# A recurrent gated layer on one core: feed-forward weights loaded third, one statistics batch for the last eight sequences, twelve table loads instead of fourteen

**Trace summary.** How to read it: one execution, slowest core, us unless ns; L and a number is a source line. 1 busy time by engine, 2 the same in 40 slices (tenths; PEclk the granted TensorE clock), 3 DMA queues, 4 the chain that set the end, 5 groups by cost and what they waited for, 6 DMA issues and landing times.

```text
span 116.7 us, 1669 instructions
## 1 busy us (share of the span) xinstructions
PE 107.5 (92%) x403; PEld 59.1 (51%) x403; DVE 105.6 (91%) x171; ACT 101.7 (87%) x176; POOL 100.8 (86%) x110
## 2 busy tenths in 40 slices
PE   4947999979999999999999999999999999999970
PEld 4934435535455546445473544755545554545550
DVE  0539999999999999999998999999999899999891
ACT  4049899999999999999999999999998999899700
POOL 2189978999999999798999999999999999997800
PEclk9999999999999999999999999999999999999996
DMA  2869960000002000200022100021111021020047
GB/s 70 244 199 404 386 248 0 0 6 3 6 0 90 0 0 0 90 0 0 18 77 90 65 25 0 0 89 43 53 41 54 0 90 72 18 90 0 0 184 265
DMA packets 6024, 8.81 MB, mean 76 GB/s; under 512 B 1536, under 2 KB 1920, under 8 KB 6016
## 3 DMA queue, kind: packets, MB, share of 16 engines
q1 hardware_dynamic: 5040, 8.72, 20.7%
q10 hardware_dynamic: 976, 0.00, 0.5%
HBM read 4.53 MB, written 4.19 MB: 75 GB/s over the span
## 4 chain that ended last, share of the span: by engine, by line
PE 74%; ACT 12%; DVE 3%; DMA 3%; POOL 3%; issue 1%; DVEq 1%; ACTq 0%; POOLq 0%
PE taken_ps L1020 32%; PE turned_ps L1001 11%; PE so_ps L1076 10%; PE v_ps L1048 10%; PE num_ps L1062 5%; PE so_ps L1082 5%; ACT xn L764 5%; DMA x_all<-in_L_attn_inputs_dram 3%; ACT L747 2%; POOL rstd L316 2%; ACT k L792 2%; ACT recept L799 2%; DVE x_all L553 2%; PE turned_ps L1076 1%; DVE gate L548 1%
## 5 line engine op out<-in xcount | busy, mean ns | idle before, releaser
L1020 PE MATMUL taken_ps<-xnT,wrkv_sb 128*128 128x512 f32 x64 | 31.8, 597 | 0.3 <-ACT k L792 0.3
L764 ACT ACTIVATE xn<-x_all,shift,rstd 128x128 f32<-128x128 f32 x48 | 20.1, 497 | 5.7 <-POOL shift L336 5.7
L384 POOL TENSOR_TENSOR mixed<-mixed,den 128x1024 f32<-128x1024 f32 (+1 forms) x10 | 19.3, 1934 | 2.0 <-ACT den L817 1.2
L527 DVE TENSOR_TENSOR_SCAN num_ps<-own_ps,kv 128x512 f32<-128x512 f32 x16 | 19.4, 1215 | 0.0
L378 POOL TENSOR_TENSOR den<-den,gk 128x1024 f32<-128x1024 f32 (+1 forms) x10 | 19.2, 1930 | 0.1
L517 DVE TENSOR_TENSOR_SCAN den<-own_ps,k 128x512 f32<-128x512 f32 x16 | 19.1, 1207 | 0.0
L747 ACT ACT_TABLE_LOAD x14 | 18.0, 1283 | 0.9 <-PEq L1243 0.7
L481 DVE BATCH_NORM_STATS2 stats<-x_all 128x6 f32<-128x256 f32 x32 | 11.7, 417 | 6.2 <-DMA x_all<-in_L_attn_inputs_dram 6.2
L1048 PE MATMUL v_ps<-xnT,wrkv_sb 128*128 128x512 f32 x32 | 16.4, 595 | 0.0
L1020 PE MATMUL taken_ps<-xdT,wdT 128*128 128x512 f32 x32 | 16.2, 599 | 0.1
L355 POOL TENSOR_TENSOR q<-xn,inv_scale 128x1024 fp8e4<-128x1024 f32 (+1 forms) x10 | 15.7, 1571 | 0.4 <-DVE inv_scale L500 0.4
(11 more groups left out here) (73 smaller groups left out, 188.2 us busy)
## 6 DMA issues: line engine op xcount, KB each, us to landing
x_all<-in_L_attn_inputs_dram SPq DMA_DIRECT2D x16, 256.0 KB, 6.6
out_dram<-x_all SPq DMA_DIRECT2D x16, 256.0 KB, 2.0
wrkv_sb<-in_L_attn_W_rkv_dram SPq DMA_DIRECT2D x1, 192.0 KB, 4.4
wf_sb<-in_L_ffn_weight_dram SPq DMA_DIRECT2D x1, 64.0 KB, 6.3
wo_sb<-in_L_attn_W_o_dram SPq DMA_DIRECT2D x1, 64.0 KB, 6.1
cols<-in_L_attn_nu_log_dram ACTq DMA_DIRECT2D x1, 0.5 KB, 3.8
cols<-in_L_attn_gamma_log_dram ACTq DMA_DIRECT2D x1, 0.5 KB, 4.0
cols<-in_L_attn_b_o_dram ACTq DMA_DIRECT2D x1, 0.5 KB, 4.6
```

The costliest lines, as they stand in the source:

```text
L384: nc.gpsimd.tensor_tensor(ring(mixed, n, m), ring(mixed, n, m), ring(den, n, m), ALU.mult)\
L527: nc.vector.tensor_tensor_scan(num_ps[:, :], lam_ps.to_broadcast([P, W]), kv[:, n % KS, :], 0.0, ALU.mult, ALU.add).then_inc(num_scanned, 1)
L764: ins = nc.scalar.activation(xn[:, n % XN, j * D:(j + 1) * D], x_all[:, n, j * D:(j + 1) * D], ACT.Identity, bias=shift[:, t:t + 1], scale ...
L1020: nc.tensor.matmul(taken_ps[i % 2][:, :], weights, moving, start=True, stop=True).then_inc(filled, 1)
```

**Old kernel.**

- runs: 119.31, 118.81, 118.44 us; median 118.81
- the profiled execution: 118.47 us
- its span in the trace: 116.7 us
- TensorE's mean granted clock: 0.992 of full speed
- busy share of the span: PE, DVE, ACT, POOL: 92%, 91%, 87%, 86%

**Computes.**

```python
xn = _layernorm(x, axis=-1)
rkv = jnp.einsum('blh,hu->blu', xn, W_rkv) + b_rkv
r, k, v = jnp.split(rkv, 3, axis=-1)
r = jax.nn.sigmoid(r)
k = jnp.exp(k)
kv = k * v
# u1, u2: y[t] = lam * y[t-1] + u[t] over kv and over k
s = ((u1 + gamma * kv) / (u2 + gamma * k + 1e-06) * r) @ W_o + b_o
xq, xs = _mx_quantize(xn)          # blocks of 32, grid of FP6 E2M3
wq, ws = _mx_quantize(weight)
g = silu((xq * xs) @ (wq * ws).T + bias)
x = x + s * g
```

**Modification.** SP issues the feed-forward weights (64 KB) third, after two sequences, and the recurrence's weights (192 KB) sixth, where the feed-forward weights stood. DVE quantises them right after its first two statistics; PE transposes them ahead of its first product, and ACT copies them ahead of the second sequence. Statistics of sequences 8 to 15 form one batch, so that one deviation, one rough value and one Newton step of 32 columns stand where two of 16 stood. The ring of normalised sequences has 8 buffers instead of 4. Every engine's list and the two tables are written in a new order, ACT's with 12 table loads instead of 14. Sequence 8 is stored after 10. The number of buffers for ACT's copies becomes a name, with the same value.

```diff
-    XN, Q, XD, XNT, XDT, KS, DEN, MIX, REC, GAT = 4, 4, 4, 8, 8, 6, 6, 6, 8, 8
+    XN, Q, XD, XNT, XDT, KS, DEN, MIX, REC, GAT = 8, 4, 4, 8, 8, 6, 6, 6, 8, 8
-    STAT_BATCHES = [(0, 1), (1, 2), (2, 4), (4, 8), (8, 12), (12, 16)]
+    STAT_BATCHES = [(0, 1), (1, 2), (2, 4), (4, 8), (8, 16)]
...
-    STORES = [0, 1, 2, 3, 4, 5, 6, 7, 8, 9, 10, 11, 12, 13, 14, 15]
+    PRODUCTS = 2
+    STORES = [0, 1, 2, 3, 4, 5, 6, 7, 9, 10, 8, 11, 12, 13, 14, 15]
...
     TAKEN = [
-        ("k", 0), ("k", 1), ("r", 0), ("r", 1), ("r", 2), ("k", 2), ("k", 3), ("k", 4), ("k", 5), ("z", 0),
+        ("k", 0), ("k", 1), ("r", 0), ("r", 1), ("k", 2), ("k", 3), ("k", 4), ("k", 5), ("r", 2), ("z", 0),
...
             load(0)
             load(1)
-            sp.dma_start(wrkv_sb[:, :], w_rkv).then_inc(wrkv_loaded, 16)
+            sp.dma_start(wf_sb[:, :], w_ffn).then_inc(wf_loaded, 16)
             load(2)
             load(3)
-            sp.dma_start(wf_sb[:, :], w_ffn).then_inc(wf_loaded, 16)
+            sp.dma_start(wrkv_sb[:, :], w_rkv).then_inc(wrkv_loaded, 16)
             sp.dma_start(wo_sb[:, :], w_o).then_inc(wo_loaded, 16)
```

More of the change, by code:

```diff
@@ L398, in _ @@
             inv_std(2)
+            normalise(2)
+            normalise(3)
             quantise(0)
-            normalise(2)
-            dequantise(0)
[L402 to L407, removed]
+            deviations(3)
+            inv_std(3)
+            normalise(4)
+            normalise(5)
+            gamma_k(0)
+            normalise(6)
+            normalise(7)
+            quantise(1)
@@ L634, in _ @@
             receive(1)
+            block_maxima(2)
+            scan_num(2)
+            block_scales(2)
+            inverse_scales(2)
+            key_values(4)
+            block_maxima(3)
+            receive(2)
+            gating(0)
+            scan_num(3)
+            block_scales(3)
+            inverse_scales(3)
+            residual(0)
+            gamma_kv(3)
+            key_values(5)
+            receive(3)
             scan_den(2)
-            scan_num(2)
-            gating(0)
-            key_values(4)
             scan_den(3)
[L640 to L647, removed]
-            block_scales(4)
-            inverse_scales(4)
-            gamma_kv(3)
+            scan_num(4)
             gating(1)
@@ L858, in _ @@
             decays()
+            copy_wdT()
             copy_xnT(1)
@@ L948, in _ @@
-            copy_xdT(9)
-            receptance(9)
-            normalise(15)
-            receptance(10)
+            copy_xdT(5)
+            receptance(9)
+            copy_xdT(6)
+            receptance(10)
+            copy_xnT(11)
+            gates(5)
+            exp_phase()
+            logarithm(6, 2)
+            keys(11)
+            inverse(6, 2)
+            copy_xnT(12)
+            silu_phase()
+            gates(6)
+            copy_xdT(7)
+            copy_xdT(8)
+            receptance(11)
@@ new lines, in _ @@
+            copy_out(5)
+            normalise(14)
+            gates(7)
+            copy_xnT(13)
+            normalise(15)
+            gates(8)
+            copy_xnT(14)
+            receptance(12)
+            exp_phase()
+            keys(12)
+            logarithm(8, 2)
+            inverse(8, 2)
+            copy_xnT(15)
+            keys(13)
+            logarithm(10, 2)
+            keys(14)
+            keys(15)
+            copy_xdT(9)
+            inverse(10, 2)
+            silu_phase()
@@ L1123, in _ @@
-            values(5)
-            transpose_xn(6)
-            ffn(1)
-            transpose_xn(7)
-            receptance(5)
+            receptance(2)
+            values(4)
+            ffn(0)
+            project(0)
+            transpose_xn(6)
+            gamma_kv(2)
+            values(5)
+            receptance(3)
+            ffn(1)
+            untranspose(0)
+            transpose_xn(7)
+            receptance(4)
+            receptance(5)
+            transpose_xd(2)
+            receptance(6)
@@ L1143, in _ @@
+            transpose_xd(4)
             transpose_xd(5)
             values(8)
+            ffn(2)
+            receptance(7)
+            values(9)
             project(2)
-            receptance(6)
+            gamma_kv(6)
+            transpose_xd(6)
+            ffn(3)
+            untranspose(2)
             ffn(4)
-            untranspose(2)
-            transpose_xd(6)
-            receptance(7)
+            receptance(8)
             project(3)
+            receptance(9)
+            values(10)
```

431 lines of the change are left out of this document (188 added, 243 removed), and 14 rows, old and new, of tables (TAKEN, TURNS).

**Outcome.** Run time went down by 0.8%.

The changed kernel took 117.69 us (median of 6 runs, 117.56 to 117.98) against 118.59 us (median of 6, 118.44 to 119.31) of the kernel before on the same chip: a ratio of 0.992 with a 95% interval of 0.9895 to 0.9947. That is 0.9 us or 0.8%, within the 1% that the prediction called no difference, though the interval leaves out a ratio of 1. It is inside both ranges and 0.3 us above the predicted 117.4. The profiled execution took 117.57 us (before: 118.47), its span 115.8 us (before: 116.7).

What follows compares the result with a forecast made beforehand. PE, nearly without a break from 25 to 110 us, bounds the kernel, DVE second. Head -0.2 and rest -1.0 give -1.2 on 118.47, so 117.3, stated as 117.4; own range 116.8 to 118.1, 8 in 10 116.0 to 119.0.

Steps and rivals of the forecast that it cites:

- Weights on DVE: DVE's start: five weight operations, 1.26 us, fit the 1.32 us idle before the third statistics, done by 7.3 at worst.
- The new wait for the output weights: DVE near 9.2 us: waits for their load until 9.62, making what queues behind 0.45 us late.
- Head -0.2: PE up to about 40.7 us: 3.0 us lost against 3.2 before, so -0.2 us.
- The forecast's own trade: PE in the head: a new 1.9 us wait at the first gamma product, for the 0.75 us wait at 25.06 removed.
- the walk: New lists followed on all five engines, each instruction at its earliest and shortest; leaves 0.7 of 2.3 us lost.
- Rest -1.0: PE behind about 41 us: two table loads and one Newton batch fewer relieve small waits, -1.0 us between -1.6 and 0.
- The full gain: Rival: ACT's relief and DVE's 0.8 us both come through, no PE slips after 41 us; -2.5, 116.0 us; chance 0.15.
- Nothing moves: Rival: DVE's lead spent in new waits, small waits behind 41 us traded for others; 118.3 us, within 0.6; chance 0.22.
- It doesn't do what it says: Rival at DVE's start: weights land after 7.1 us, third statistics move, free up to POOL's 9.87; part of the forecast.
- Late denominators: Rival at projection 2: POOL's ratio slips by one pair operation, 2.37 us, and PE waits; 119.7 us; chance 0.12.
- The checks named: Marks expected in the new profile: weights' time, DVE and gamma waits, projection 2, 12 table loads, last projection at 109 to 109.5.
- Neither sign of being wrong: Wrong if PE stands over 1 us between 41 and 105 us, or late loads move its first product past 11.5.

Runs made afterwards that it cites:

- less ACT: The kernel before with two of ACT's three normalisation tiles of sequences 11 to 14 left out: 118.40 us against 118.72, ratio 0.9980.
- less POOL: The kernel before without the last statistics batch's deviations and Newton step: 118.35 us against 118.72, ratio 0.9976.
- the split batch: The changed kernel with the last eight sequences' statistics in two batches of four again: 118.45 us against 118.40, ratio 0.9983.
- the weights late again: The changed kernel, new load order kept, with DVE's five weight operations, PE's transpose and ACT's copy moved later: 122.65 us against 118.44, ratio 1.023.
- both moves together: The changed kernel with output weights' scaling behind DVE's first kv scan and PE's first gamma product behind the second values: 117.23 us against 118.40, ratio 0.9868.

**Why the prediction was right or wrong.**

**Weights on DVE: right.** The load came in time, the five operations stand at 5.71 to 7.06 as worked out, and the hole is filled. That they are cheap depends on what POOL runs beside them, here instructions of four columns, which the prediction didn't see.

**The new wait for the output weights: right in place and size.** 0.42 us at 9.09 against 0.45 at 9.62; the load landed 0.5 us sooner. What it costs in the end is 0.1 to 0.2 us: the prediction had the block maxima queue behind it, and left out that they wait for POOL's normalisation until 9.28 in any case.

**Head -0.2: too large, and not by its reason.** The gain is about 0.1. The earlier start gave 0.20, which was not foreseen: the forecast left the landing of the first sequence where it was. The forecast's own trade (a wait at the gamma product for the one at 25.06) cost 0.1 instead of gaining 0.2. A part of the error is a reading: "3.0 lost against 3.2" takes the 3.2 from the chain's 40.45, and by the timeline it was 3.0, so that the walk itself found no gain. The wait was 1.30 instead of 1.9 us, since DVE's scan came at 16.04 and not at 16.9.

**Rest -1.0: the term that was mis-sized.** It measured -0.77. The step that did not hold is "I take -1.0, nearer to the walk because all four engines came out ahead": the lead up to 72 us did reach the end, but behind 79 us, where the table loads were saved, nothing came on top of it. From 41 us to the end of its last matmul PE still lost 1.5 us, where it had lost 2.4 (by the timeline) and the walk had left 0.7. The reason given with it, ACT's relief by two table loads, is not what the trace shows: the gain lies ahead of 79 us and the saved loads behind it. What the trace does show is two slips gone that stood behind POOL. For the one around 62.02 the saved batch is a likely cause, as leaving it out of the old lists takes that slip away, too. The one at 43.26 stands in all four profiles of the old lists, less ACT and less POOL among them, each time 0.10 us behind POOL's tenth normalisation. So the new order or the ring of 8 took it away; no run separates these, and the later store was not tried by itself. That the sum came out 0.3 us from the forecast is partly luck: the start that nobody foresaw stands in for the head's trade.

**The rivals.** "The full gain" fell: PE kept its slips. "Nothing moves" (118.3, within 0.6) fell by its mechanism, as PE lost 0.77 us less behind 41 us, and by the time only at its edge. "It doesn't do what it says" fell with the landing at 1.63 + 4.1 = 5.7. "Late denominators" didn't happen, but it was close: 0.16 us between POOL's ratio and projection 2, where the walk had 0.1, and 1.9 us more on POOL (the split batch) makes PE wait 0.26 us there and 0.71 at 38.74, and turns the gain into nothing.

**The checks named.** Five weight operations between 5.8 and 7.4, DVE's wait ahead of the output weights, a wait of 1 to 2 us at the gamma product, projection 2 near 54 without a wait and 12 loads all came. The last projection at 109.51 is at the edge of "109 to 109.5". Neither sign of being wrong came: PE's first product starts at 10.70, and nowhere between 41 and 105 us does PE stand for 1 us.

**What to carry to other kernels.**

Where four engines are nearly full, price a saving by what waits for it, not by its own duration: 3.1 us of ACT or 1.9 of POOL taken out of the old order gave 0.3 to 0.4 us by the medians, and what the latter gave was a slip of PE that had stood behind POOL. Work put into the new order cost half of its length (DVE, POOL) or all of it (ACT). When two starts are compared, take both from the same view. A wait taken out of the middle comes back further on (1.30 us removed, 0.93 found again, 0.22 gained). And before small DVE operations are put into a hole, look at what POOL runs beside it.

**What the hardware showed beyond expectation.**

- What is loaded third (64 KB or 192 KB) moves the landing of the first sequence: 4.1 us against 4.35 to 4.45.
- Small DVE operations on SBUF took up to ten times their length (1.71 against 0.17 us) beside POOL's instructions of 0.7 to 1.3 us, and ended with them; beside one of 0.45 us another kept its 0.17 us.
- A pause of PE can cost more than its length. Behind a wait of 2.50 us the granted clock was 0.57 over 4 us, mostly the level of 1.2 GHz, and behind one of 4.30 us the same:

```profile
26.00:30.00 4.00, 3.07 (x5) 1.42 (x6) 3.08 (x6) 0.00 (x0) 1.26 (x1) 0.57 0.01 4
```

This stretch is of the kernel with the weights late again. Behind the wait of 1.30 us in the changed kernel the granted clock stayed at 1.00 from 17.4 to 21 us. The length of the wait does not decide alone: behind the 2.24 us ahead of its first transposes it stayed at 1.00 as well (10 to 14 us), as it did behind 2.58 us with both moves together, while behind 1.63 us with less POOL in the kernel before it fell to 0.57.
